# Segment sums of a gated graph network: gathered rows as the moving operand, one-hots as weights, sums transposed a step later

### Which function is being tuned?

```python
h = jnp.maximum(_layernorm(x, axis=-1), 0.0)
h = h @ lin_w.T + lin_b
for i in range(3):
    m = h @ weight[i]
    agg = jax.ops.segment_sum(m[src], dst, num_segments=n_nodes)
    h = gru_cell(agg, h, w_ih, w_hh, b_ih, b_hh)
return x + h
```

### Which lines change?

The roles of the two operands of the gathered sums are swapped. Before, each piece of 128 gathered rows (128x128) was a weight and a 36-column one-hot moved through it: 24 matmuls a step, into two windows with features on partitions. After, a one-hot of 72 columns (both windows of the step side by side) is the weight and the whole gathered row of 384 values moves: 8 matmuls a step, into a PSUM tile of 72 nodes x 384. VectorE then adds up the three pieces with one `tensor_reduce` into SBUF (`add_pieces`), TensorE transposes that 72x128 tile one step later (`transpose_sums`), and VectorE adds the two windows to `aggT` as before, also one step later (`add_step(layer, s - 1, n - 1)`). The schedule of the GRU tiles moves by one step. The one-hots are made 72 wide, from a row of numbers that runs from -36. To make room, the statistics of the prologue share the bytes of the one-hots, `npre` shares `gn`'s, and `sums` takes `npre`'s; those declarations are cut below.

```diff
@@ -102,11 +102,11 @@
     def ready_after(layer, t):
         quads = min(NQ, int(bound(t)) + 1)
         if layer == 0:
-            return -(-quads // 2) - 1
+            return -(-quads // 2)
         last = quads - 1
         k, offset = last // SQ, last % SQ
         steps = k * GSB - 1 if offset < DQ else k * GSB + (offset - DQ) // 2
-        return max(steps, superblock_step(k))
+        return max(steps + 1, superblock_step(k))
 
     def schedule(layer):
         at = {}
...
@@ -118,13 +118,13 @@
         return at
 
     TILES_AT = [schedule(layer) for layer in range(LAYERS)]
-    TILES_LAST = [{STEPS[layer] + TILE_SPACING[layer] * t: t for t in range(NT)} for layer in range(LAYERS)]
+    TILES_LAST = [{STEPS[layer] + 1 + TILE_SPACING[layer] * t: t for t in range(NT)} for layer in range(LAYERS)]
 
     def all_steps(layer, tiles_at):
         return range(max(tiles_at) + 1 + LOW_LAG[layer])
 
     def added(layer, s):
-        return 2 * (STEP0[layer] + min(s, STEPS[layer]))
+        return 2 * (STEP0[layer] + min(max(s - 1, 0), STEPS[layer]))
 
     def dense_done(layer, s):
         if layer == 0:
...
@@ -153,9 +153,10 @@
         whh = sb("whh", [P, 3 * P])
         wmsg = sb("wmsg", [P, (LAYERS - 1) * P])
         ident = sb("ident", [P, P])
-        onehot = sb("onehot", [P, 3, 2 * QC, W], BF16)
+        onehot_r = sb("onehot_region", [P, 3 * 2 * QC * W])
         iota_hi = sb("iota_round", [P, RW], F16)
-        iota_lo = sb("iota_block", [P, P], BF16)
+        iota_pair = sb("iota_block", [P, W + P], BF16)
+        iota_lo = iota_pair[:, W:W + P]
         plan = sb("plan", [1, 2, NQ], I32)
         flags = sb("flags", [1, 2], I32)
         small = sb("small", [P, 24])
...
@@ -182,8 +183,11 @@
         def half_at(reg, byte, n, dt):
             return reg[:, byte // 4:byte // 4 + n // 2].bitcast(dt)
 
+        npre_at = 5
+        sums = [temps[:, npre_at * TN + b * P:npre_at * TN + (b + 1) * P] for b in range(2)]
         hbuf = [temps[:, b * TN:(b + 1) * TN] for b in range(2)]
-        gr, gz, gn, npre, blend, hnew, r1, xres = (temps[:, (2 + b) * TN:(3 + b) * TN] for b in range(8))
+        gr, gz, gn, blend, hnew, r1, xres = (temps[:, b * TN:(b + 1) * TN] for b in (2, 3, 4, 6, 7, 8, 9))
+        npre = gn
         mst = r1
 
         res = half_at(region, 0, NB * MW, BF16).rearrange("p (b d) -> p b d", d=MW)
...
@@ -331,8 +339,14 @@
         GATE_HN, GATE_IN = psum[:, 2, 0:TN], psum[:, 2, TN:2 * TN]
         MSG = psum[:, 3, 0:TN]
 
-        def window(n, q):
-            return psum[:, 4 + n % 2, q * W:(q + 1) * W]
+        def node_sums(n):
+            return psum[0:2 * W, 4 + n % 2, 0:MW]
+
+        def both_windows(n):
+            return psum[:, 4 + n % 2, MW:MW + 2 * W]
+
+        def window(n, h):
+            return psum[:, 4 + n % 2, MW + h * W:MW + (h + 1) * W]
 
         def tile_rows(dram, row0, n=TN):
             return dram[row0:row0 + n, :].rearrange("(b p) d -> p b d", p=P)
...
@@ -707,13 +721,14 @@
                 pe.wait_ge(s_rows[n % RING], 16 * 2 * QC * (n // RING + 1))
 
             def sum_chunk(n, i):
-                h, c = i // QC, i % QC
-                for k in range(PIECES):
-                    mm = nc.tensor.matmul(window(n, h), rows[:, n % RING, i, k * P:(k + 1) * P],
-                                          onehot[:, n % 3, i, :], start=(c == 0 and k == 0),
-                                          stop=(c == QC - 1 and k == PIECES - 1))
+                mm = nc.tensor.matmul(node_sums(n), onehot[:, n % 3, i, :], rows[:, n % RING, i, :], start=(i == 0),
+                                      stop=(i == 2 * QC - 1))
                 if i == 2 * QC - 1:
                     mm.then_inc(s_sum, 1)
+
+            def transpose_sums(n):
+                pe.wait_ge(s_red, n + 1)
+                nc.tensor.transpose(both_windows(n), sums[n % 2][0:2 * W, :], ident[0:2 * W, 0:2 * W]).then_inc(s_tr, 1)
 
             def count_round(r):
                 j, i = r // ROUNDS, r % ROUNDS
...
@@ -802,6 +817,8 @@
                         rows_ready(n)
                         for i in range(2 * QC):
                             sum_chunk(n, i)
+                    if 1 <= s <= STEPS[layer]:
+                        transpose_sums(n - 1)
                     if s - 2 in tiles_at:
                         next_messages(layer, tiles_at[s - 2])
                     if s in tiles_at:
...
@@ -876,7 +893,7 @@
             nc.vector.tensor_tensor(bias_rz, bias[:, 0:2], bias[:, 3:5], ALU.add).then_inc(s_brz, 1)
             dve.wait_ge(s_const, 6)
             nc.vector.tensor_copy(iota_hi[:], iota_i).then_inc(s_iota, 1)
-            nc.vector.tensor_copy(iota_lo[:], iota_i[:, 0:P]).then_inc(s_iota, 1)
+            nc.vector.tensor_scalar(iota_pair[:], iota_i[:, 0:W + P], -float(W), None, ALU.add).then_inc(s_iota, 1)
             nc.vector.tensor_copy(group_f, group_i).then_inc(s_iota, 1)
             nc.vector.tensor_copy(tile_bound, xhi_i[:, 0:1]).then_inc(s_dst, 1)
 
...
@@ -1030,11 +1047,19 @@
                     dve.wait_ge(s_sum, n - 2)
                 for h, q in enumerate(quads_of(layer, s)):
                     for c in range(QC):
-                        made = nc.vector.tensor_scalar(onehot[:, n % 3, h * QC + c, :], iota_lo[:, 0:W],
+                        made = nc.vector.tensor_scalar(onehot[:, n % 3, h * QC + c, :],
+                                                       iota_pair[:, W - h * W:3 * W - h * W],
                                                        edge_rel[:, q * QC + c:q * QC + c + 1], None, ALU.is_equal)
                 made.then_inc(s_oh, 1)
 
             lows = {}
+
+            def add_pieces(n):
+                dve.wait_ge(s_sum, n + 1)
+                if n >= 2:
+                    dve.wait_ge(s_tr, n - 1)
+                nc.vector.tensor_reduce(sums[n % 2][0:2 * W, :], node_sums(n).rearrange("p (k d) -> p d k", d=P), AX_X,
+                                        ALU.add).then_inc(s_red, 1)
 
             def add_step(layer, s, n):
                 if s % 2 == 0 and layer == 0:
...
@@ -1044,11 +1069,11 @@
                     first = quads_of(layer, s)[0]
                     for k, value in enumerate(lows_of(first, min(4, SQ - first % SQ))):
                         lows[first + k] = value
-                dve.wait_ge(s_sum, n + 1)
+                dve.wait_ge(s_tr, n + 1)
                 if s == 0 and layer:
                     dve.wait_ge(s_zero, NT * layer)
-                if layer:
-                    dve.wait_ge(s_dadd, max(dense_done(layer, s), 1)) if dense_done(layer, s) else None
+                if layer and dense_done(layer, s + 1):
+                    dve.wait_ge(s_dadd, dense_done(layer, s + 1))
                 for h, q in enumerate(quads_of(layer, s)):
                     cols = aggT[:, bass.ds(lows[q], W)]
                     if n or h:
...
@@ -1151,7 +1176,9 @@
                 for s in all_steps(layer, tiles_at):
                     n = STEP0[layer] + s
                     if s < STEPS[layer]:
-                        add_step(layer, s, n)
+                        add_pieces(n)
+                    if 1 <= s <= STEPS[layer]:
+                        add_step(layer, s - 1, n - 1)
                     if layer == 0 and s == BUILD_FROM - 1:
                         for i in range(PARTS):
                             dve.wait_ge(s_res[i], 16)
```

More of the change, by code:

```diff
@@ L243, in gated_graph_layers @@
         xcount = half_at(temps, 8 * TN * 4, RW, F16)
[L245 to L248, removed]
+        PBLK = PRO * PTB
+        onehot = half_at(onehot_r, 0, 3 * 2 * QC * 2 * W, BF16).rearrange("p (b c w) -> p b c w", b=3, w=2 * W)
+        bn = onehot_r[:, 0:6 * PBLK].rearrange("p (b k) -> p b k", k=6)
+        meanvar = onehot_r[:, 6 * PBLK:8 * PBLK].rearrange("p (b k) -> p b k", k=2)
+        std = onehot_r[:, 8 * PBLK:9 * PBLK]
+        rstd = onehot_r[:, 9 * PBLK:10 * PBLK]
         s_w = sem("weights_loaded")
@@ L287, in gated_graph_layers @@
         s_sum = sem("step_summed")
+        s_red = sem("pieces_added_up")
+        s_tr = sem("step_sums_transposed")
         s_add = sem("gathered_sums_added")
@@ L490, in std_of @@
                 act.wait_ge(s_var, i + 1)
-                nc.scalar.activation(std[:], meanvar[:, :, 1], ACT.Sqrt, bias=eps).then_inc(s_std, 1)
+                nc.scalar.activation(std, meanvar[:, :, 1], ACT.Sqrt, bias=eps).then_inc(s_std, 1)
             std_of(0)
@@ L850, in _ @@
                 dve.wait_ge(s_std, i + 1)
-                nc.vector.reciprocal(rstd[:], std[:]).then_inc(s_rstd, 1)
+                nc.vector.reciprocal(rstd, std).then_inc(s_rstd, 1)
                 dve.wait_ge(s_rstd, i + 1)
@@ L990, in extra_windows @@
                             for c in range(QC):
-                                key_step(nc.vector.tensor_scalar(xlo[:, c, :], iota_lo[:], xlow[:, c:c + 1], None,
+                                key_step(nc.vector.tensor_scalar(xlo[:, c, :], iota_lo, xlow[:, c:c + 1], None,
```

(2 more changed lines are left out.)

### What did one profiled run look like?

The page is one execution under the profiler, slowest core; times in us unless marked ns, Lnnn a source line. Parts: engine busy times, 40 slices in busy tenths (PEclk is TensorE's granted clock), DMA queues, the critical chain, the costliest instruction groups (busy, mean ns, idle before and its releaser), DMA issues.

```text
span 4682.5 us, 84102 instructions
## 1 busy us (share of the span) xinstructions
PE 3548.5 (76%) x31796; PEld 2437.6 (52%) x31797; DVE 1801.3 (38%) x7602; ACT 1107.5 (24%) x2162; POOL 3445.9 (74%) x3518
## 2 busy tenths in 40 slices
PE   5256666666555666665289999999987999999998
PEld 4145555555455555554145565565654555555555
DVE  7445554544454545443222233232331222222233
ACT  4044444444344444443000110110110000000000
POOL 4777777777777777777577777777756777777775
PEclk8577777777777777777599999999988999999999
DMA  6556666655555666666568777887886877878776
GB/s 214 169 157 175 183 180 178 184 170 166 169 170 169 187 179 179 178 172 199 149 223 262 256 253 254 260 257 243 262 257 208 260 247 251 264 241 262 253 251 186
DMA packets 726237, 992.59 MB, mean 212 GB/s; under 512 B 74424, under 2 KB 606520, under 8 KB 725816
## 3 DMA queue, kind: packets, MB, share of 16 engines
q1 hardware_dynamic: 471336, 582.73, 38.4%
q0 software_dynamic: 165888, 339.96, 26.1%
q10 hardware_dynamic: 88592, 64.25, 4.4%
HBM read 755.57 MB, written 231.08 MB: 211 GB/s over the span
## 4 chain that ended last, share of the span: by engine, by line
POOL 41%; PE 39%; issue 14%; DMA 3%; DVE 3%; DVEq 1%; ACT 0%; POOLq 0%; ACTq 0%; SPq 0%
POOL ring_region L473 41%; PE psum L754 29%; PE psum L700 3%; PE psum L712 2%; DMA ring_region<-messages,edge_src 2%; DVE aggT L1070 1%; DVEq L1023 1%; PE psum L672 1%; PE psum L674 1%; PE psum L673 1%; PE psum L645 1%; PE psum L685 1%; DVE pieces_region L858 1%; PE psum L655 0%; DMA temps<-states 0%
## 5 line engine op out<-in xcount | busy, mean ns | idle before, releaser
L473 POOL DMA_INDIRECT ring_region<-messages,edge_src x3456 | 3385.4, 980 | 1141.5 <-issue 1034.9
L754 PE MATMUL psum<-stage_region,pieces_region 128*128 128x432 f16 x9408 | 1773.7, 348 | 0.0
L754 PEld LDWEIGHTS psum<-stage_region,pieces_region 128*128 128x128 bf16 x9408 | 915.1, 98 | 798.5 <-issue 28.2
L1056 DVE TENSOR_TENSOR aggT<-aggT,psum 128x36 f32 x864 | 166.2, 192 | 2206.7 <-PE psum L712 1976.7
L734 PE MATMUL psum<-pieces_region,stage_region 128*128 128x112 bf16 (+1 forms) x5376 | 868.1, 250 | 143.8 <-ACT pieces_region L593 131.4
L712 PE MATMUL psum<-onehot,ring_region 128*128 128x36 bf16 x10368 | 345.2, 184 | 819.2 <-DMA ring_region<-messages,edge_src 802.8
L593 ACT CAST pieces_region<-psum 128x504 f16<-128x504 f32 x1344 | 750.9, 579 | 497.6 <-PE psum L734 476.1
L712 PEld LDWEIGHTS psum<-onehot,ring_region 128*128 128x128 bf16 x10368 | 325.6, 100 | 891.0 <-issue 841.3
L734 PEld LDWEIGHTS psum<-pieces_region,stage_region 128*128 128x128 bf16 x5376 | 594.6, 112 | 277.3 <-issue 244.9
L732 PE MATMUL psum<-pieces_region,stage_region 128*128 128x112 bf16 (+2 forms) x4032 | 735.9, 254 | 0.0
L529 ACT ACTIVATE temps<-psum,small 128x256 f32<-128x256 f32 x147 | 69.7, 474 | 2122.6 <-PE psum L700 1966.1
(11 more groups left out here) (92 smaller groups left out, 1399.5 us busy)
## 6 DMA issues: line engine op xcount, KB each, us to landing
stage_region<-counts SPq DMA_DIRECT2D x448, 768.0 KB
counts<-pieces_region SPq DMA_DIRECT2D x192, 896.0 KB
ring_region<-messages,edge_src POOLq DMA_INDIRECT x3456
pieces_region<-messages SPq DMA_DIRECT2D x21, 1344.0 KB, 17.7
temps<-states ACTq DMA_DIRECT2D x147, 128.0 KB
messages<-pieces_out ACTq DMA_DIRECT2D x98, 192.0 KB
states<-temps ACTq DMA_DIRECT2D x98, 128.0 KB
messages<-ring_region SPq DMA_DIRECT2D x25, 384.0 KB, 2.9
```

Source lines behind the costliest of these rows:

```text
L473: nc.gpsimd.indirect_dma_start(out=rows[:, n % RING, h * QC + c, :], out_offset=None, in_=messages[layer], in_offset=bass.IndirectOffsetOn ...
L754: mm = nc.tensor.matmul(psum[:, 6 + kg % 2, 0:DQ * W], res[:, b, piece * P:(piece + 1) * P], stage[v % ABUF][:, :, cols], start=(b == 0 an ...
L1056: nc.vector.tensor_tensor(cols, cols, window(n, h), ALU.add).then_inc(s_add, 1)
```

### What were the times without the change?

| what | before |
|---|---|
| median of 3 runs | 4667.01 us (4661.57 to 4677.71) |
| profiled execution, its own time | 4684.35 us |
| its span | 4682.5 us |
| busy: PE, GpSimd, VectorE, ScalarE | 76%, 74%, 38%, 24% |
| chain that ended last: GpSimd, PE, issue | 41%, 39%, 14% |
| 500 to 1000 us (layer 0): PE busy, VectorE busy, granted clock | 313.42 us, 250.56 us, 0.77 |
| 2400 to 2900 us (layer 1): PE busy, VectorE busy, granted clock | 488.78 us, 148.74 us, 0.99 |
| 4000 to 4500 us (layer 2): PE busy, VectorE busy, granted clock | 485.92 us, 139.76 us, 0.98 |

### Faster or slower?

Slower: a run takes 2.9% more time than it did.

The kernel after takes 4800.99 us (median of 8 runs, 4793.53 to 4814.07), the kernel before 4669.66 us beside it: a ratio of 1.0286 (95% interval 1.0270 to 1.0301), 131.3 us slower. The forecast was 4837 us, from 4795 to 4870.

A forecast was written before the change was run, and what follows sets the result against it. The prediction took TensorE, nearly level with GpSimd, to set the time in layers 1 and 2, and GpSimd to pace layer 0. It summed 4667 + 160 + 10 = 4837 us, between 4795 and 4870 us.

The forecast's parts named there:

- TensorE's cost of a step: In each of 224 steps of layers 1 and 2: columns 0.70 us more, new transpose about 0.1 us, 179 us in all.
- What idle time takes up: In layers 1 and 2, TensorE's idle time absorbs some 0.08 us a step, 18 us, leaving about 160 us.
- The extra step and VectorE in layers 1 and 2: VectorE's wider one-hots and reduction (estimated 0.6 us) fit beside its 50%; the extra step ending each layer adds 5 us.
- Layer 0: GpSimd paces it; TensorE's sums, 1 to 2 us longer, fit its 3.2 us waits; slower gathers add 5 us.
- The way to no loss: In layers 1 and 2 GpSimd sets the step, floor 10.05 us; kernel near 4660 us; faster 0.04, within 0.3% 0.03.

### Why was the prediction right, and its one mis-sized term?

The main cause is TensorE's time in layers 1 and 2. The swap turns 24 matmuls of 36 moving columns a step into 8 of 384, so 864 columns become 3072, and TensorE, which was idle for only 5% of these layers, needs 1.30 us for what took 0.60 us. GpSimd, which set part of the pace before, now waits for TensorE to free the ring. With 1280 columns in place of 3072, and all else of the change kept, the kernel took 4679.6 us, 11 us over the kernel before, in place of 131 us. With the old kernel given extra TensorE work and nothing else of the change (four more matmuls of 384 columns a step in layers 1 and 2, about 193 us in place of the change's 175.6 us), it took 4812.4 us, 143.9 us over the kernel before.

- **TensorE's cost of a step.** Forecast 0.70 us for the columns and about 0.1 us for the transpose, 179 us in 224 steps. Measured by starts: 0.70 us, and 0.06 to 0.07 us; 175.6 us over both layers. Right. It was read from the pace of the neighbouring dense matmuls (0.423 ns a column), not from the modelled mean durations. The Trainium skill, "TensorE: Matmul & The Clock Gate", section "Back-to-back issue gap", gives N/2.4 + 2.5 ns as the gap of single matmuls, and about 131 ns as the sustained pace for N = 512 with weight loads. This trace sides with the first: 1.30 us / 8 = 162 ns for 384 columns (the formula gives 162.5 ns), weights reloaded for every one.
- **What idle time takes up.** This is the term that was mis-sized. The forecast let TensorE's idle time absorb 18 us of the 179 (0.08 us a step, with no row behind it), and counted on 160 us. Layers 1 and 2 grew by 115.6 us, so 60 us were taken up: TensorE's idle time there fell from 110.0 to 77.7 us, its other work became 30.9 us cheaper (2067.6 to 2036.7 us), and the waits for the layers' first rows were 3 us longer. Of the fall in idle time 18 us lie in the middle of the layers and 15 us in the first and last twelfth of each, where 61 of the 110 us had been. The forecast read 98% busy from the middle of a layer (777.79 us, 97%, in the 800 us that it names); the same count over both whole layers gives 94% (1109.68 of 1185 us and 1095.13 of 1161 us). And it had no term for cheaper other work. That came with the clock, whose granted share rose from 0.97 to 0.98 in both layers: dense matmuls followed each other at the same pace before and after, 183 ns at the higher of the clock's two levels (2.4 GHz) and 354 ns at the lower (1.2 GHz), but 124 of them ran at the lower level before and 48 after, which is the 13 us that the dense blocks gained. Of TensorE's other matmuls (not the gathered sums) 110 ran at the lower level before and 68 after; the remaining 18 us were not split further.
- **The place in the range.** 4801 us is 6 us above the lower bound of 4795, and single runs went down to 4793.5. The direction and the mechanism were right; that a term off by a factor of three still left the time inside the range was in part luck.
- **The extra step and VectorE in layers 1 and 2.** Forecast as small. Right: with them all in place but few columns, layers 1 and 2 took 2339.4 us against 2342.8 us before. The reduction took 0.553 us where 0.6 us had been estimated, without a row. With the reduction made twice in each step, layers 1 and 2 took 2454.5 us against 2458.4 us.
- **Layer 0.** Forecast: paced by GpSimd, 5 us for slower gathers. It held in the main: TensorE had its longer sums there too, still waited 322.1 us for rows in 1300 us (400.7 before), and layer 1 began 8 us later (2336.0 and 2343.9 us). Single executions scatter by about that much. With the longer sums in layer 0 a second trace, with more matmuls in layers 1 and 2 alone, has layer 1 begin at 2347.6 us; with short sums it began at 2328.2 us (the old layer 0) and at 2330.6 us (few columns, the reduction in place). So the later start goes with the longer sums rather than with the reduction, as far as five executions tell. A second reduction in every step made the gathers of layer 0 slower, 1008 to 1029 ns, and layer 1 began at 2371.2 us; so VectorE's added work can lengthen this layer.
- **The way to no loss** that was named, GpSimd's floor of 10.05 us a step, did not come: the step took 10.74 us in the middle of layer 1, and GpSimd's wait for TensorE rose from 12.9 to 53.2 us in 800 us.

Left open: the 11 us that remained with few columns, and how much of the change's loss lies in layer 0; both are near the scatter of single executions.

### What carries over to other kernels?

Before exchanging the operands of a matmul, count the moving columns, not the instructions: here a third of the matmuls with fewer weight loads took 2.2 times as long (1.30 us against 0.60 us), since a 36-column one-hot was the cheap thing to move (25 ns a matmul against 162 ns). When two engines are nearly level, work added to one of them shows in the time with a slope below one (0.65 to 0.79 here), because it also fills that engine's waits, and here it also ran less at the lower clock level; read the idle time over the whole stretch in which the change acts, ends included, before sizing that slope, and test it by adding dummy work, whose real cost is to be read from the starts around it.

### What did the runs show of the hardware that was not expected?

- Weights of 36 columns were not loaded ahead. Four matmuls of 384 columns with 36-column weights took 0.76 us between the dense blocks and the sums of the old kernel, with 72-column weights in the new kernel 0.65 us. In the first case the weight load began with the matmul (both at 2617.36 us, after 0.36 us of idle time on that side), in the kernel after 0.18 us ahead of it (2701.61 and 2701.79 us). The gap was there on the way back to 128-column weights as well: about 0.09 us on either side. The Trainium skill, "TensorEngine Tiling (Array Packing)", section "Key Properties", says that changing the tiling mode drains TensorE. If a 36-column weight counts as another mode than a full one, that would give such a gap on either side; no run here tests it.
- GpSimd's gathers in layer 0 took 948 to 953 ns on average where they did not overlap VectorE's wide one-hots for the counts (SBUF to SBUF), and 1104 to 1234 ns where they did, in all six traces; one that began 0.12 us after such an operation took 2.90 us. Half a microsecond more of VectorE a step, in a reduction that reads PSUM, did not slow the gathers beside it (951 ns), but raised the mean of all from 1008 to 1029 ns through longer overlaps with the one-hots (1142 and 1234 ns). The profile records no wait of the one engine for the other there.
